# Graph layer on one core: the inner eviction ahead of a mask, and score operands ahead of messages

**Profiler page.** How to read it: one execution, slowest core, us unless ns; L and a number is a source line. 1 busy time by engine, 2 the same in 40 slices (tenths; PEclk the granted TensorE clock), 3 DMA queues, 4 the chain that set the end, 5 groups by cost and what they waited for, 6 DMA issues and landing times.

```text
span 408.6 us, 6435 instructions
## 1 busy us (share of the span) xinstructions
PE 392.9 (96%) x2188; PEld 323.9 (79%) x2188; DVE 331.8 (81%) x558; ACT 242.5 (59%) x304; POOL 129.2 (32%) x96
## 2 busy tenths in 40 slices
PE   8999899999999999999999999999999999999991
PEld 8877588887888778888788877887788887888781
DVE  6999973999569985799848996599957998567875
ACT  2972585546855577447856477644784568553552
POOL 1006503066303543065130662126430552300112
PEclk9999999999999999999999999999999999999996
DMA  7744253223713345322641237132352125321011
GB/s 231 282 139 156 78 180 104 85 71 115 246 51 103 104 116 192 103 64 90 224 135 53 101 98 259 54 103 93 111 207 96 58 103 164 132 68 51 0 53 51
DMA packets 21824, 48.26 MB, mean 118 GB/s; under 512 B 2352, under 2 KB 11440, under 8 KB 21680
## 3 DMA queue, kind: packets, MB, share of 16 engines
q1 hardware_dynamic: 21808, 48.06, 35.4%
HBM read 43.85 MB, written 4.19 MB: 118 GB/s over the span
## 4 chain that ended last, share of the span: by engine, by line
PE 52%; DVE 31%; issue 14%; ACT 2%; DVEq 0%; POOL 0%; ACTq 0%; POOLq 0%
PE ps_m L386 22%; PE ps_c L444 11%; DVE a_f L929 6%; PE ps_n L414 6%; PE ps_n L418 4%; DVE gates L1086 3%; PE ps_s L398 3%; DVE stats L1097 3%; DVE gates L1081 2%; DVE ab L1036 2%; DVE a_lo L934 2%; DVE gates L1075 2%; PE ps_n L616 2%; DVE ab L1014 2%; PE ps_s L386 1%
## 5 line engine op out<-in xcount | busy, mean ns | idle before, releaser
L692 ACT ACTIVATE a_f<-ps_s 128x1024 f32<-128x1024 f32 x64 | 65.8, 1029 | 97.3 <-PE ps_s L398 96.7
L929 DVE TENSOR_TENSOR a_f<-a_f,adj_ring 128x1024 f32<-128x1024 f32 x64 | 80.0, 1249 | 38.4 <-ACT a_f L692 38.3
L444 PE MATMUL ps_c<-d_hi,w_hi 128*128 128x256 f32 x320 | 88.6, 285 | 3.8 <-DVE ab L1036 3.6
L444 PE MATMUL ps_c<-d_lo,w_hi 128*128 128x256 f32 x320 | 88.1, 283 | 0.0
L444 PE MATMUL ps_c<-d_hi,w_lo 128*128 128x256 f32 x320 | 88.1, 283 | 0.0
L444 PEld LDWEIGHTS ps_c<-d_hi,w_hi 128*128 128x128 f32 x320 | 59.2, 189 | 8.9 <-issue 4.1
L444 PEld LDWEIGHTS ps_c<-d_lo,w_hi 128*128 128x128 f32 x320 | 59.5, 189 | 2.2
L444 PEld LDWEIGHTS ps_c<-d_hi,w_lo 128*128 128x128 f32 x320 | 59.4, 189 | 1.0
L418 PE MATMUL ps_n<-a_f,msg 128*128 128x512 f32 x116 | 54.5, 592 | 0.0
L181 POOL TENSOR_TENSOR e_f<-h_f 128x520 f32<-128x520 f32 x7 | 12.0, 1719 | 125.6 <-ACT h_f L713 98.9
L398 PE MATMUL ps_s<-score_r,score_l 128*128 128x512 f32 x128 | 48.3, 458 | 1.7 <-ACT score_r L765 1.7
(11 more groups left out here) (233 smaller groups left out, 805.5 us busy)
## 6 DMA issues: line engine op xcount, KB each, us to landing
adj_ring<-adjT_in SPq DMA_DIRECT2D x64, 512.0 KB, 3.3
x_f<-xT_in SPq DMA_DIRECT2D x8, 512.0 KB, 3.9
x_gate<-xT_in SPq DMA_DIRECT2D x8, 512.0 KB, 4.7
out<-gates SPq DMA_DIRECT2D x32, 128.0 KB, 1.9
gates<-w_c_in SPq DMA_DIRECT2D x1, 1024.0 KB, 5.6
msg<-w_hh_in SPq DMA_DIRECT2D x1, 192.0 KB, 6.8
msg<-w_ih_in SPq DMA_DIRECT2D x1, 192.0 KB, 6.6
x_gate<-w_ih_in SPq DMA_DIRECT2D x1, 192.0 KB, 6.8
```

The costliest lines, as they stand in the source:

```text
L444: return pe.matmul(ps_c[:, at:at + T], w_at(w_lo if s == 2 else w_hi, k, t), (d_lo if s == 1 else d_hi)[:, d, t:t + T], start=begins, stop ...
L692: act.activation(a_f[c % ABUF][:], ps_s[:], ACT.Exp, scale=-1.0).then_inc(exp_done, 1)
L929: dve.tensor_tensor(a_f[c % ABUF][:], a_f[c % ABUF][:], adj_ring[:, c % SLOTS, :], ALU.mult).then_inc(masked, 1)
```

**Starting point.**

- time, median of 3 runs: 408.99 us (408.64 to 409.49)
- time of the profiled execution: 410.9 us
- its span: 408.6 us
- granted TensorE clock, mean: 0.992
- TensorE busy: 392.9 us (96%)
- VectorE busy: 331.8 us (81%)
- ScalarE busy: 242.5 us (59%)
- GpSimd busy: 129.2 us (32%)
- chain that ended last: PE 52%, DVE 31%, issue 14%, ACT 2%

**Task.**

```python
h = relu(bn(conv1d(xc, conv1_w, 0)))                 # xc: x with channels first
x_conv = relu(bn(conv1d(h, conv2_w, 8)) + xc)        # 17 taps
s = x @ w_se.T + b_se
dist = sq[:, :, None] + sq[:, None, :] - 2.0 * einsum('bnd,bmd->bnm', s, s)
A = exp(-dist) * adj
msg = relu(x @ w_msg.T + b_msg)
x_nmp = einsum('bnm,bmd->bnd', A, msg)
gi = concatenate([x_conv, x_nmp], -1) @ w_ih.T + b_ih
gh = x @ w_hh.T + b_hh
r = sigmoid(gi_r + gh_r); z = sigmoid(gi_z + gh_z)
n = tanh(gi_n + r * gh_n)
x = layernorm(x + (1 - z) * n + z * x)
```

**Change tried.** On VectorE, `y_inner` of chunk 7 moves from behind the mask to ahead of it, in the first batch and in the six middle ones. On ScalarE, in the first batch, `both_operands` of the next batch moves ahead of `msg_high` and of its wait for the gate weights. The last batch is unchanged, and no operation is added or dropped.

```diff
@@ scalar, batch
                     if c == 6 and not last:
                         ee_high(b + 1, True)
-                    if c == 7 and first:
-                        act.wait_ge(w_gates_lo_set, 2)
-                        msg_high(b + 1, 1 - p, False)
                     if c == 6 and not first:
                         a_high(b, c)
                     if c == 7 and not last:
                         both_operands(b + 1)
                     if c == 7 and first:
+                        act.wait_ge(w_gates_lo_set, 2)
+                        msg_high(b + 1, 1 - p, False)
                         msg_parts_high(1 - p)
@@ vector, first_batch
                 if c == 5:
                     y_mid(b, p)
+                if c == 7:
+                    y_inner(b, p)
                 mask(b, c)
...
                 if c == 7:
-                    y_inner(b, p)
                     msg_low(b + 1, 1 - p)
```

**After the run.** Change in run time: +0.35%.

The change is slower by about a third of a per cent: 410.40 us median of six runs (409.74 to 411.53) against 409.08 us of before, timed beside it (408.59 to 409.49), a ratio of 1.0035 with a 95% interval of 1.0021 to 1.0049.

A forecast was written before the change was run, and what follows sets the result against it. The prediction took the r gate, released by the copy of hn, to bound the batch borders; 408.99 - 1.0 (first batch) - 0.2 = 407.8 us, with 406.6 to 408.8 us eight times in ten.

The forecast's parts named there:

- 1.0 us less at this place: First batch: operand copies ahead of the messages fill ScalarE's idle time, so copy of hn and r gate come about 1.0 us earlier.
- the inner eviction would gain nothing in the middle batches: Middle-batch borders: TensorE's saved wait turns into a wait before the r gate, released by copy of hn; 0 to 0.1 us each.
- The strongest way to a slower end: Later chunk 7 mask delays last message product and n some 0.2 us at seven borders, first batch gains nothing: 410.4 us; slower 0.04.

**Why the prediction was wrong.**

The main cause of the slower time is the order of the operand copies and the messages in the first batch: it puts ScalarE's copy of hn (the product `gh_n`, taken out of the PSUM tile that the r gate needs next) 0.85 us later than in the usual execution. The smaller part is one mask that GpSimd holds up for 0.5 us in a middle batch.

In the usual execution of the unchanged kernel (28 of 35 runs took at most 409.60 us, and the one traced at 409.46 us stands for them) the gate weights are ready before ScalarE ends the exponential of chunk 7 (at 44.71 against 46.03 us), so in the kernel before the messages ran at once and covered the time that TensorE needs to transpose the score rows. With the copies first, ScalarE stands idle 0.75 us for those transposes, and the messages, the outer eviction behind them and the copy of hn come later. In every trace the copy of hn begins 6.15 to 6.17 us after the start of the high messages (the part of the messages that ScalarE rounds for the products), so what delays those delays the r gate. The copy of hn began 55.32 - 36.74 = 18.58 us after the mask of chunk 5 in an unchanged execution of 409.46 us; with the operand copies alone 19.46 us after it, with the whole change 55.77 - 36.34 = 19.43 us, so 0.85 us later. By time, the operand copies alone took the median from 409.07 to 410.08 us.

The prediction had counted on 1.0 us less at this place, because ScalarE stood idle 1.83 us for the gate weights before the messages. That step failed. The reading was right for the execution that was profiled and not for the kernel: there VectorE's split of the weights took 3.19 us beside an operation of GpSimd, in the unchanged kernel traced again 0.95 us. In the profiled execution the copy of hn began 56.88 - 36.38 = 20.50 us after the mask of chunk 5; against that the change did gain 1.07 us, just what was predicted. The mechanism itself holds where its condition does. With VectorE made to wait for GpSimd, so that the weights are always late, the same reorder took the kernel from 411.05 to 410.26 us. So the sign of this part of the change hangs on whether the weights come before or after the end of one exponential. The four traces with the copies first, two with early and two with late weights, all have 19.43 to 19.46 us: the new order makes the copy of hn independent of the weights, at a place between the two of the old order. A warning stood in the numbers: the profiled execution took 410.9 us, outside the 408.64 to 409.49 of the timed runs.

GpSimd also holds the mask of chunk 7 of the first batch, 2.02 us in the unchanged kernel traced again and 2.25 us with the change, but that is not the cause: VectorE still waits for the messages behind it, 0.80 and 2.58 us.

That the inner eviction would gain nothing in the middle batches was right. TensorE's wait for it, 3.6 us over six borders, became waits for the copy of hn, 4.9 us with the first batch and 4.2 us with the inner eviction moved alone, and the r gate's weight load began 0.06 us after that copy in both traces. The prediction counted 0 to 0.1 us of gain a border. What it left out is a cost: the mask of chunk 7, moved 1.2 us later, now meets GpSimd's inner differences of the next batch. In the trace of the change the timeline of VectorE and GpSimd at the border before batch 6 reads:

```profile
288.85 0.75 POOL L200 TENSOR_TENSOR d_f<-h_f 128x260 f32<-128x260 f32 x1
289.57 0.64 POOL L201 TENSOR_TENSOR d_f<-h_f 128x259 f32<-128x259 f32 x1
289.58 1.71 DVE L928 TENSOR_TENSOR a_f<-a_f,adj_ring 128x1024 f32<-128x1024 f32 x1
```

At the border before batch 5 the mask is recorded first, and at the border before batch 2 the records stand as before batch 6:

```profile
241.44 1.26 DVE L928 TENSOR_TENSOR a_f<-a_f,adj_ring 128x1024 f32<-128x1024 f32 x1
241.58 1.63 POOL L201 TENSOR_TENSOR d_f<-h_f 128x259 f32<-128x259 f32 x1
...
97.05 1.73 POOL L201 TENSOR_TENSOR d_f<-h_f 128x259 f32<-128x259 f32 x1
97.06 1.21 DVE L928 TENSOR_TENSOR a_f<-a_f,adj_ring 128x1024 f32<-128x1024 f32 x1
```

One of the two is held at each of the six borders: in five GpSimd's difference took 1.63 to 1.73 us instead of 0.64 and the mask at most 1.28 us, and before batch 6 the mask took 1.71 us instead of 1.21. Which of the two is held can't be read from the starts in the records, since GpSimd's is 0.01 us ahead both before batch 6 and before batch 2. The Trainium skill, "SBUF — State Buffer", section "SBUF: two separate sides", says that an operation of VectorE with two SBUF inputs and one of GpSimd that reads SBUF share a port pair as an exclusive lock, and that the one that starts first holds it to its end. These rows agree in that one of the two is always held; which one truly started first they do not show.

The sum closes on the traces. From the first to the last copy of hn it is 345.00 - 55.77 = 289.23 us with the change and 343.98 - 55.32 = 288.66 us in the unchanged kernel, 0.57 us more, of which the one mask of 1.71 us explains about 0.5: from one copy to the next it is 48.58 us at that border and 48.09 to 48.18 at the other five. With the 0.85 us of the first batch that is 1.4 us; the profiled execution of the change had reached the mask of chunk 5 0.40 us sooner, and 1.0 us is what the spans differ by (408.2 against 407.2). The medians differ by 1.32 us. With GpSimd made to wait for the mask the kernel took 409.74 us, and the stretch between the first and the last copy of hn was 288.67 us again.

The strongest way to a slower end that the prediction named had the right time, 410.4 us, and the wrong reason: that the later mask holds up the last message product at every border while the first batch gains nothing. TensorE's waits after show no wait of that product, and the first batch does not stand still but loses 0.85 us. That its time came out is luck.

What stays open is what decides between early and late gate weights in an execution. In the six traces in which nothing forces the order, GpSimd's operation is recorded 0.55 to 0.87 us ahead of the split; four have early weights and two late ones, and the unchanged program gave both.

**What to carry to other kernels.**

Before a sum is built on one wait, see whether the profiled execution's own time lies among the timed runs; if it does not, its longest waits may be the accident. Two operations that wait for different engines are best ordered by which input is ready first in the usual execution: putting the later one first adds its wait to the path, here 0.75 us. And when an operation is moved on VectorE, look at what GpSimd does in the new place as well as at the semaphores, since the two can hold each other up without any dependence.

**What the runs showed of the hardware.**

A short operation can pay for a long one: late in the first batch the square of 128x32 elements on VectorE took 1.73 to 1.74 us beside GpSimd's differences, in both traces of the unchanged kernel and in that of the change, and 0.19 us near 9.5 us, where no operation of GpSimd ran.

The order of the starts in the records does not always tell who waits. In the second trace of the unchanged kernel GpSimd's operation is recorded from 42.74 us and the weight split from 43.29, yet the split took its short 0.95 us and GpSimd's 4.25 us was the long one; in the first trace they are recorded from 42.36 and 43.23, and the split took 3.19 us. The ends tell more. In the first trace the split ended 0.81 us after GpSimd's operation (46.42 against 45.61); in the second GpSimd's ended 2.28 us after the two splits (46.99 against 44.71), close to the 2.40 to 2.42 us that it takes in the later batches. So the one that came late ran nearly whole behind the other. The Trainium skill, "Perfetto Trace Analysis", section "GPSIMD Engine Instruction", says that the span reported for a GpSimd instruction is unreliable; these rows agree.
